# One layer (attention and feed-forward side by side) with every operation placed anew in the five engines' queues

**Profiler page.** How to read it: one execution, slowest core, us unless ns; L and a number is a source line. 1 busy time by engine, 2 the same in 40 slices (tenths; PEclk the granted TensorE clock), 3 DMA queues, 4 the chain that set the end, 5 groups by cost and what they waited for, 6 DMA issues and landing times.

```text
span 1840.1 us, 38678 instructions
## 1 busy us (share of the span) xinstructions
PE 1743.8 (95%) x12804; PEld 1116.5 (61%) x12804; DVE 1456.4 (79%) x5196; ACT 1306.3 (71%) x2536; POOL 1163.6 (63%) x1070
## 2 busy tenths in 40 slices
PE   3799999999999999999999999999999999999995
PEld 2556666666665666665666666666666666666652
DVE  3678888888887888888888888888888878888760
ACT  2477777777776777777777777777777777777752
POOL 2456776666676666676666677666667766666731
PEclk9899999999999999999999999999999999999985
DMA  7335454433544443445444455544345544435421
GB/s 144 88 75 119 115 128 103 119 95 95 129 113 117 115 95 97 117 113 130 102 109 99 101 121 122 126 105 102 97 110 119 124 111 117 94 96 122 102 50 48
DMA packets 140174, 197.04 MB, mean 107 GB/s; under 512 B 27048, under 2 KB 80424, under 8 KB 139976
## 3 DMA queue, kind: packets, MB, share of 16 engines
q10 hardware_dynamic: 56624, 101.35, 23.6%
q1 hardware_dynamic: 83352, 93.22, 21.1%
HBM read 52.83 MB, written 18.87 MB: 39 GB/s over the span
## 4 chain that ended last, share of the span: by engine, by line
PE 65%; DVE 12%; POOL 7%; DMA 6%; issue 4%; ACT 3%; SPq 2%; POOLq 0%; ACTq 0%; DVEq 0%
PE av_ps L463 15%; PE unit_ps L365 13%; PE unit_ps L359 13%; PE exp_ps L449 11%; PE max_ps L433 10%; DVE max_ps L652 7%; DMA rec<-rscratch 3%; POOL mb_lo L769 2%; DMA rscratch<-sums 2%; POOL parts L764 2%; POOL xa_lo L799 2%; DVE act_sb L704 2%; DVE mx L652 2%; PE unit_ps L393 1%; ACT xa_hi L614 1%
## 5 line engine op out<-in xcount | busy, mean ns | idle before, releaser
L652 DVE CUSTOM_DVE_ANT_0 max_ps<-max_ps,causal 128x128 f32<-128x128 f32 (+3 forms) x2048 | 948.5, 514 | 184.6 <-PE max_ps L433 183.9
L449 PE MATMUL exp_ps<-q_stack,k_stack 64*128 64x256 f32 (+2 forms) x2048 | 533.6, 380 | 10.1 <-ACT p_second L519 5.7
L433 PE MATMUL max_ps<-k_stack,q_stack 62*128 62x256 f32 (+2 forms) x2048 | 483.7, 372 | 12.6 <-DVE mx L652 12.0
L449 PEld LDWEIGHTS exp_ps<-q_stack,k_stack 64*128 64x128 f32 x2048 | 293.8, 187 | 212.0 <-issue 87.0
L519 ACT ACTIVATE p_first<-exp_ps 128x512 f32<-128x512 f32 x512 | 290.2, 600 | 146.0 <-PE exp_ps L449 137.9
L433 PEld LDWEIGHTS max_ps<-k_stack,q_stack 62*128 62x128 f32 x2048 | 267.7, 186 | 131.5 <-DVE mx L652 59.7
L519 ACT ACTIVATE p_second<-exp_ps 128x384 f32<-128x384 f32 x512 | 242.4, 495 | 107.5 <-PE exp_ps L449 101.5
L652 DVE DVE_READ_ACCUMULATOR2_ANT mx<- 128x1 f32 x2048 | 282.1, 138 | 0.0
L747 POOL TENSOR_SCALAR_AFFINE_SELECT p_first<-p_first 128x512 f32<-128x512 f32 x128 | 83.8, 655 | 229.9 <-ACT p_first L519 229.9
L760 POOL TENSOR_TENSOR rot<-rot,tmp 128x512 f32<-128x512 f32 x64 | 82.7, 1293 | 134.2 <-DVE tmp L694 134.2
L519 ACT ACTIVATE p_third<-exp_ps 128x512 f32<-128x512 f32 x256 | 150.0, 591 | 19.0 <-PE exp_ps L449 14.3
(11 more groups left out here) (126 smaller groups left out, 4145.1 us busy)
## 6 DMA issues: line engine op xcount, KB each, us to landing
q_stack<-parts ACTq DMA_DIRECT2D x192, 256.0 KB, 4.3
k_stack<-parts ACTq DMA_DIRECT2D x192, 256.0 KB, 4.7
x_in<-in_x SPq DMA_DIRECT2D x32, 512.0 KB, 5.5
y<-in_x SPq DMA_DIRECT2D x32, 512.0 KB, 3.9
num<-av_sb SPq DMA_DIRECT2D x256, 64.0 KB, 3.4
rec<-rscratch SPq DMA_DIRECT2D x32, 512.0 KB, 4.5
out_x<-y SPq DMA_DIRECT2D x32, 512.0 KB, 3.2
q_stack<-negm_hi SPq DMA_DIRECT2D x128, 8.0 KB
```

The lines of the kernel that those rows point to most:

```text
L433: last = nc.tensor.matmul(max_ps[:, t % MAX_BANKS, 2 * P * a:2 * P * a + keys], q_stack[par][rows, slot, P * qt:P * qt + P], k_stack[par][ ...
L449: last = nc.tensor.matmul(exp_view(u)[:, h, :], k_stack[par][rows, slot, P * kt:P * kt + P], q_stack[par][rows, slot, q0:S], start=True, s ...
L652: last = nc.vector.tensor_tensor_reduce(out=max_ps[:, t % MAX_BANKS, col:col + keys], in0=max_ps[:, t % MAX_BANKS, col:col + keys], in1=ca ...
```

**Old kernel.**

| | before |
|---|---|
| median of 3 runs | 1847.29 us |
| the profiled execution | 1841.9 us, span 1840.1 us |
| TensorE matmul (PE) busy | 1743.8 us, 95% |
| VectorE (DVE) busy | 1456.4 us, 79% |
| ScalarE (ACT) busy | 1306.3 us, 71% |
| GpSimd (POOL) busy | 1163.6 us, 63% |
| chain that ended last | PE 65%, DVE 12%, POOL 7%, DMA 6%, issue 4%, ACT 3% |

**Reference program.**

```python
x = L0_attn_x                       # (32, 512, 256), float32
xn = layernorm(x)
# attention: 16 heads of 16, rotary positions, causal
Q, K, V = (xn @ W.T + b for W, b in ((Wq, bq), (Wk, bk), (Wv, bv)))
Q, K = rope(Q), rope(K)
weights = softmax(where(causal, Q @ K.T / sqrt(16), -1e9))
attn = (weights @ V) @ Wo.T + bo
# feed-forward with a shift by one token
xr = mu_r * xn + (1 - mu_r) * x_prev ; xk = mu_k * xn + (1 - mu_k) * x_prev
ffn = sigmoid(xr @ W_r.T) * (square(relu(xk @ W_k.T)) @ W_v.T)
out = x + attn + ffn
```

**Change tried.** Only the numbers in the tables are changed; the functions that issue the work, the shapes, the buffers and the number of instructions stay as they are. What moves is the order inside each engine's queue, the assignment of units to the two banks of PSUM that comes with it, and for some operations the iteration in which they run. By the change's own description a batch element now has 49 changes of the array's shape in place of 54. The tables left out below (the maxima's reductions, sends, loads, the exponentials on ScalarE, masks and copies) are renumbered in the same way.

```diff
--- before.py
+++ after.py
@@ -41,52 +41,52 @@
 
 
 AT = {
-    "load_x": 22, "stats0": 125, "stats1": 229, "stats2": 258, "stats3": 272, "aggr": 322, "rstd": 631, "center0": 593,
-    "center1": 620, "center2": 621, "center3": 643, "T0": 554, "T1": 604, "read_T0": 670, "read_T1": 680, "low_T0": 462,
-    "low_T1": 475, "mix_k0": 467, "mix_r0": 469, "mix_k1": 486, "mix_r1": 500, "mix_k_hi": 816, "mix_k_lo": 892,
-    "mix_r_hi": 1317, "mix_r_lo": 1429, "QA": 665, "QA+": 676, "QB": 683, "QB+": 693, "KA": 749, "KA+": 847, "KB": 899,
-    "KB+": 912, "rope_QA": 535, "rope_QB": 594, "rope_KA": 784, "rope_KB": 921, "rope_add_q": 852, "split_q": 793,
-    "split_q_lo": 890, "rope_add_k": 1004, "split_k": 1017, "split_k_lo": 1367, "V0": 747, "V0+": 818, "V1": 863,
-    "V1+": 874, "read_V0": 830, "read_V1": 859, "K0": 959, "K0+": 964, "K1": 966, "K1+": 1113, "read_K0": 894,
-    "read_K1": 1284, "square": 1339, "ksq_hi": 1469, "ksq_lo": 1580, "R0": 1309, "R0+": 1457, "R1": 1312, "R1+": 1488,
-    "read_R0": 1514, "read_R1": 1590, "sigmoid": 1736, "F0": 1526, "F0+": 1564, "F1": 1573, "F1+": 1576,
-    "read_F0": 1417, "read_F1": 1443, "load_y": 1759, "y_bias": 2008, "y_gate": 2012, "gather0": 2619, "gather1": 2784,
-    "recip": 2870, "spread": 2927, "spread_read": 3053, "normalize": 3123, "attn_hi": 3162, "attn_lo": 3392, "O0": 3293,
-    "O0+": 3297, "O1": 3302, "O1+": 3305, "read_O0": 3253, "read_O1": 3300, "store": 3650,
+    "load_x": 204, "stats0": 23, "stats1": 35, "stats2": 56, "stats3": 86, "aggr": 197, "rstd": 718, "center0": 682,
+    "center1": 709, "center2": 715, "center3": 716, "T0": 609, "T1": 637, "read_T0": 722, "read_T1": 729, "low_T0": 387,
+    "low_T1": 393, "mix_k0": 388, "mix_r0": 391, "mix_k1": 394, "mix_r1": 397, "mix_k_hi": 1073, "mix_k_lo": 1063,
+    "mix_r_hi": 1360, "mix_r_lo": 1532, "QA": 672, "QA+": 673, "QB": 683, "QB+": 690, "KA": 762, "KA+": 834, "KB": 961,
+    "KB+": 974, "rope_QA": 480, "rope_QB": 482, "rope_KA": 538, "rope_KB": 621, "rope_add_q": 941, "split_q": 891,
+    "split_q_lo": 1041, "rope_add_k": 1066, "split_k": 1142, "split_k_lo": 1486, "V0": 720, "V0+": 814, "V1": 838,
+    "V1+": 947, "read_V0": 925, "read_V1": 1077, "K0": 1049, "K0+": 1058, "K1": 1056, "K1+": 1060, "read_K0": 1206,
+    "read_K1": 1341, "square": 1430, "ksq_hi": 1519, "ksq_lo": 1608, "R0": 1400, "R0+": 1513, "R1": 1404, "R1+": 1522,
+    "read_R0": 1613, "read_R1": 1644, "sigmoid": 1737, "F0": 1559, "F0+": 1578, "F1": 1630, "F1+": 1631,
+    "read_F0": 1272, "read_F1": 1321, "load_y": 1702, "y_bias": 1872, "y_gate": 2153, "gather0": 2728, "gather1": 3124,
+    "recip": 2627, "spread": 3132, "spread_read": 3270, "normalize": 2917, "attn_hi": 3266, "attn_lo": 3458, "O0": 3384,
+    "O0+": 3387, "O1": 3392, "O1+": 3397, "read_O0": 3059, "read_O1": 3115, "store": 3410,
 }
 
 MAX_AT = [
-    [1489, 1492, 1496, 1558, 1563, 1566, 1567, 1571, 1588, 1677, 1691, 1692],
-    [1755, 1756, 1757, 1794, 1807, 1832, 1833, 1843, 1857, 1861, 1890, 1892],
-    [1895, 1964, 1973, 1975, 2026, 2033, 2036, 2100, 2104, 2142, 2154, 2156],
-    [2175, 2178, 2283, 2287, 2292, 2323, 2329, 2340, 2354, 2448, 2459, 2475],
+    [1524, 1546, 1547, 1585, 1604, 1607, 1634, 1653, 1654, 1684, 1686, 1687],
+    [1732, 1734, 1751, 1772, 1787, 1823, 1851, 1852, 1873, 1895, 1944, 1974],
+    [1975, 2021, 2050, 2067, 2117, 2124, 2125, 2136, 2189, 2190, 2229, 2269],
+    [2282, 2316, 2322, 2332, 2380, 2388, 2415, 2418, 2432, 2473, 2523, 2532],
 ]
...
 EXP_PE_AT = [
-    [1839, 1841, 1855, 1888, 1897, 1899, 1921, 1963, 1972, 1979, 2014, 2060],
-    [2097, 2103, 2143, 2144, 2169, 2174, 2181, 2212, 2213, 2314, 2324, 2331],
-    [2337, 2347, 2445, 2462, 2477, 2522, 2539, 2573, 2579, 2593, 2594, 2603],
-    [2702, 2708, 2709, 2714, 2717, 2749, 2750, 2763, 2764, 2793, 2810, 2819],
+    [1791, 1842, 1854, 1966, 1968, 1981, 1984, 2018, 2026, 2064, 2102, 2121],
+    [2132, 2170, 2199, 2228, 2270, 2277, 2315, 2321, 2333, 2382, 2391, 2409],
+    [2419, 2433, 2467, 2531, 2533, 2555, 2563, 2587, 2592, 2630, 2653, 2683],
+    [2690, 2691, 2709, 2712, 2713, 2752, 2753, 2759, 2760, 2793, 2809, 2814],
 ]
...
-AV_AT = [[2061, 2078, 2145, 2170], [2190, 2322, 2443, 2454], [2687, 2699, 2704, 2705], [2761, 2842, 2848, 2849]]
...
+AV_AT = [[2130, 2237, 2263, 2278], [2325, 2395, 2481, 2518], [2686, 2689, 2693, 2698], [2755, 2852, 2853, 2859]]
...
 GROUP_TABLES = (MAX_AT, TURN_AT, M_AT, HIGH_AT, LOW_AT, SEND_AT, LOAD_AT, EXP_PE_AT, EXP_AT, MASK_AT, AV_AT, COPY_AT)
 
 STEPS = sorted({t % SPAN for t in list(AT.values()) + [t for table in GROUP_TABLES for row in table for t in row]})
```

More of the change, by code:

```diff
@@ L56 @@
 }
 MAX_AT = [
[4 rows of a table removed]
[4 rows of a table added]
 ]
 TURN_AT = [
[4 rows of a table removed]
-]
[L70 to L74, removed]
[4 rows of a table added]
+]
+M_AT = [[1730], [1999], [2324], [2582]]
+HIGH_AT = [[1836], [2131], [2375], [2715]]
+LOW_AT = [[1510], [1717], [2006], [2287]]
+SEND_AT = [[1708, 1888], [2176, 2244], [2318, 2372], [2466, 2692]]
@@ L75 @@
+LOAD_AT = [[922, 996, 1032, 1065, 1098, 1116], [1289, 1345, 1347, 1419, 1466, 1501]]
 EXP_PE_AT = [
[4 rows of a table removed]
[4 rows of a table added]
 ]
 EXP_AT = [
[4 rows of a table removed]
-]
-MASK_AT = [[2018, 2139, 2280, 2335], [2364, 2399, 2463, 2480], [2739, 2868, 2880, 2891], [2899, 2913, 2920, 2937]]
-AV_AT = [[2061, 2078, 2145, 2170], [2190, 2322, 2443, 2454], [2687, 2699, 2704, 2705], [2761, 2842, 2848, 2849]]
-COPY_AT = [[2153], [2518], [2762], [2845]]
[4 rows of a table added]
+]
+MASK_AT = [[2081, 2103, 2120, 2407], [2431, 2529, 2588, 2590], [2727, 2871, 2879, 2884], [2930, 3013, 3075, 3079]]
@@ L90 @@
+AV_AT = [[2130, 2237, 2263, 2278], [2325, 2395, 2481, 2518], [2686, 2689, 2693, 2698], [2755, 2852, 2853, 2859]]
+COPY_AT = [[2359], [2584], [2856], [2969]]
 GROUP_TABLES = (MAX_AT, TURN_AT, M_AT, HIGH_AT, LOW_AT, SEND_AT, LOAD_AT, EXP_PE_AT, EXP_AT, MASK_AT, AV_AT, COPY_AT)
```

**Outcome.** The kernel now needs 1.6% less time.

The kernel after takes 1817.09 us (median of four runs, 1815.90 to 1817.36) against 1845.82 us for the kernel before beside it (four runs, 1842.91 to 1847.69). The ratio is 0.9842, 95% interval 0.9828 to 0.9857: faster by 28.7 us. The profiled execution of after took 1817.28 us; that of before, 1841.9, was the fastest seen of it, so the two traces differ by only 24.6 us of span.

What follows compares the result with a forecast made beforehand. The prediction took TensorE to set the pace, busy 54.27 of 55.00 us. From 1847.3 us it took 16 for fewer changes of shape, with waits about nothing and fill and drain hardly touched: 1832 us, between 1810 and 1860.

Steps and rivals of the forecast that it cites:

- the direction: Whole kernel: faster by over 0.3% at chance 0.62, within 0.3% at 0.15, slower by over 0.3% at 0.23.
- The number of changes: TensorE's queue: five fewer changes of the array's shape a batch element, times 32 elements.
- all of it is on the path: The 16 us saved by fewer changes of shape shorten the kernel in full, because TensorE is the path.
- The price of a change: On TensorE, each change of the array's shape costs about 0.08 to 0.1 us, not hidden by anything; 16 us in all.
- The balance of waits is about nothing: Scores' weight loads waiting for ScalarE and VectorE, 76.9 and 59.7 us, may fall or rise; net about nothing, with wide uncertainty.
- The way to the other side: Score bursts wait longer for ScalarE and VectorE: 136.6 us grows by a quarter, 34 us, all reaching TensorE; about 1865 us.

**Why the forecast had the direction right and half the size.**

**The main cause.** TensorE sets the pace, and a change of the array's shape costs it 0.17 to 0.19 us. The new order has five fewer a batch element, and five over 31 periods at that price are 26 to 29 us, about the gain measured, 28.7 us (1845.82 to 1817.09). That they agree so closely is in part luck, since other gains and losses, read from the traces below, nearly cancel. Putting six changes back into the kernel after, with no other queue touched, made it 32 us slower (27 to 37), which is 0.17 us each and all of the gain. But this price is net only where the readers of the scores keep up. With five changes taken out of the kernel before by moving TensorE's operations alone, it became 14 us slower (ratio 1.0077). Moving two scores of the kernel after to other runs of scores, with its 50 changes kept, cost 30 us (1846.51, ratio 1.0006 to before). And with VectorE's or ScalarE's queue of before, the kernel after took 1957.73 and 1958.79 us against 1851.03 for before. So the change gains because TensorE's fewer changes come together with queues on VectorE and ScalarE that fit its order.

**The number of changes and that all of it is on the path: right.** The traces have 55 and 50 changes a batch element, where the forecast went by the description's 54 and 49. PE was busy 54.27 of 55 us in both kernels, and in the chain that ended last its share went from 65% to 86%.

**The price of a change: wrong, and this is the step that failed.** The forecast added up five changes fewer, 32 elements and 0.1 us a change to 16 us. It had read two delays of 0.08 and 0.1 us and took them for two sizes of one cost, "about 0.08 to 0.1 us". They are two parts of each change: the first start in the new shape comes 0.08 us late, and the second start another 0.10 us late. Added, they give 0.18 us, and 5 x 0.18 x 32 is 29 us where the forecast had 16. Runs of one shape say the same: three, nine and twelve whole-array matmuls of 512 columns take 0.89, 2.29 and 2.99 us until the next shape starts, a fixed 0.19 us beside 0.233 for each, and a run less is a change less. The Trainium skill, in the section Key Properties of TensorEngine Tiling (Array Packing), says that changing the tiling mode drains the engine. The trace agrees in direction: inside a run of 256-column matmuls each starts 0.16 us before the one ahead ends, and the first of the next shape only 0.08 us before. As the ends are modelled, it does not show whether the array is empty by then. The page gives no time for it.

**"The balance of waits is about nothing": close in sum, wrong in its parts.** The time of a batch element can be divided into a floor, which is what its runs of one shape take when they wait for nothing, and waiting. By this a batch element went from 54.30 to 53.56 us in the mean. Five changes fewer take 0.91 us away. The two row halves of the score runs are better matched, with 512 fewer columns in the longer ones, which is 0.23 us and was not foreseen. Longer score runs then wait more for their readers, 0.65 us in the median element. And elements in which something comes late became rarer or milder, 0.25 us less (mean over median period 0.41 before, 0.16 after); the three falls of the clock in the trace of before are part of this. Over 31 periods: 28 and 7 us gained, 20 given back, 8 gained, together 23 us, and start and end give 2 more, against 24.6 us between the two traces. Only the first term was isolated by a run; the others are read from the traces. One long score run in TensorE's timeline of the kernel after:

```profile
1221.98 1.06 PE L463 MATMUL av_ps<-p_first,v_sb 128*32 128x512 f32 x8
1223.47 0.47 PE L449 MATMUL exp_ps<-q_stack,k_stack 64*128 64x512 f32 x1 [0.43 <-ACT p_last L519]
1223.47 0.64 PE L433 MATMUL max_ps<-k_stack,q_stack 62*128 62x256 f32 x3
1223.82 0.40 PE L449 MATMUL exp_ps<-q_stack,k_stack 64*128 64x512 f32 x1
1224.06 0.33 PE L433 MATMUL max_ps<-k_stack,q_stack 62*128 62x384 f32 x1
1224.63 0.98 PE L449 MATMUL exp_ps<-q_stack,k_stack 64*128 64x512 f32 x2 [0.24 <-ACT p_first L519]
1225.12 0.49 PE L433 MATMUL max_ps<-k_stack,q_stack 62*128 62x512 f32 x1
1225.55 0.85 PE L463 MATMUL av_ps<-p_second,v_sb 128*32 128x384 f32 x8
```

TensorE stands twice for ScalarE here, 0.43 and 0.24 us, in an element where nothing came late. That is the price at which the fewer changes were bought.

**The late elements.** In the kernel before, VectorE's queue has the product of the attention output with the reciprocals (`rec`) ahead of the next reductions, and it stands there until a transfer lands. VectorE's timeline of before, and then TensorE's:

```profile
586.80 1.66 DVE L711 TENSOR_TENSOR rec<-num,rec 128x1024 f32<-128x1024 f32 x1 [2.00 <-DMA rec<-rscratch]
```

```profile
586.23 0.50 PE L433 MATMUL max_ps<-k_stack,q_stack 62*128 62x512 f32 x1
589.04 0.50 PE L433 MATMUL max_ps<-k_stack,q_stack 62*128 62x512 f32 x1 [2.31 <-DVE mx L652]
```

That element took 57.1 us where 53.9 is the rule. The wait was not all of it: 1.1 us after TensorE went on, its granted clock fell from 1.00 to 0.50 for 3.4 us. The two other falls, too, came 0.6 and 0.8 us after a wait of TensorE for the same maxima (1.54 and 1.33 us), behind a late transfer of the same kind; after another wait of 1.29 us the clock stayed. So in the trace of before these three late transfers cost twice, by the wait and by up to 1.7 us of clock (half of 3.4 us, an estimate). VectorE's waits between 150 and 1700 us, before and then after:

```profile
DVE max_ps L652 <- PE max_ps L433: 145.4, 227, 1.4
DVE negm_lo L659 <- ACT negm_hi L535: 70.7, 29, 3.4
...
DVE rec L711 <- DMA rec<-rscratch: 11.0, 13, 2.0
```

```profile
DVE max_ps L652 <- PE max_ps L433: 161.6, 204, 2.1
...
DVE rec L711 <- DMA rec<-rscratch: 3.5, 6, 1.5
```

The wait for the transfer fell from 13 times and 11.0 us to 6 times and 3.5 us, and the wait of 2.4 us a batch element at `negm_lo`, the low part of the maxima's row, is gone; in VectorE's new queue four reductions of the next group stand ahead of it for the third group, where none did. What these two are worth alone was not measured.

**The way to the other side.** The forecast feared that waits for ScalarE and VectorE grow by 34 us. They did grow, by some 20 us in the median element's terms, but against a gain in the floor of 35 us, where the forecast had 16. In the kernel before with five changes taken out of TensorE's queue alone this very way came true, and it lost 14 us.

**What to carry to other kernels.**

Price a change of shape from both of its sides, the late first start and the late second one, or from the fixed part of whole runs of different length; here it is 0.17 to 0.19 us. Then ask of every run that a change joins whether its readers can follow: whole-array work between two runs of scores is time in which the readers empty the banks, and taking it away can cost more than the changes saved. When an order is changed on one engine, change those of the engines that read its results with it; here one old queue (VectorE's or ScalarE's) cost over 100 us against the kernel before.

**What the runs showed of the hardware that I had not expected.**

- Joining two runs of scores that fill the same few result banks gained nothing in the one place followed: 2.16 us as two runs with three units between them, 2.14 us as one run without the units.
- The two row halves of the array do not hide an uneven split: a run of scores without waits takes 0.233 us for each 512 columns of its longer half. With 1024 more columns in the longer halves, 0.47 us a batch element by the floor, the period grew by 1.16 us, since waits grew as well.
- A short wait of TensorE can cost more than itself. In the trace of before the granted clock fell to 0.50 for 3.4 us three times in the steady state, each time within 1.1 us of TensorE going on after it had stood 1.3 to 2.3 us. And the time of a run goes with its mean granted clock: of 21 runs of the kernel before on one chip the fastest (1836.72 us) had 0.979 and the slowest (1857.78 us) 0.969, and 0.010 of 1850 us is 18 of the 21 us between them, an estimate. That late transfers are behind the falls in all of these runs was not shown. The kernel after stayed within 1.5 us in four runs, on another chip.
